# Graph transformer in fp32: scores on four row groups and four banks shared with the transposes

### What does this kernel compute?

```python
nx = _ln(x, ln1_g, ln1_b)
q, k, v = nx @ wq + bq, nx @ wk + bk, nx @ wv + bv          # 8 heads of 32
bias = jnp.where(adj_matrix > 0, 0.1 * edge_attr_matrix * adjf, -jnp.inf)[:, None]
scores = jnp.einsum('bhqd,bhkd->bhqk', q, k) / np.sqrt(HD) + bias
attn = jax.nn.softmax(scores, axis=-1)
x1 = residual + (einsum(attn, v) @ wo + bo)
x = x1 + gelu(_ln(x1, ln2_g, ln2_b) @ w1 + b1) @ w2 + b2
# second layer
q, k, v = x @ Wq.T + bq, x @ Wk.T + bk, x @ Wv.T + bv
scores = jnp.where(mask, MASK_VAL, jnp.einsum('bhnd,bhmd->bhnm', qh, kh))
pros = jax.nn.softmax(scores, axis=-1)
z = z_init = vh
for _ in range(4):
    z = 0.9 * jnp.einsum('bhnm,bhmd->bhnd', pros, z) + 0.1 * z_init
y = x + h_prime                                              # z with the heads side by side
return (y - mu) / jnp.sqrt(var + LN_EPS) * gamma + beta
```

### Which lines change?

One issue of scores now makes all four rounds of a pair, into four banks, with the row group as the innermost loop; before, an issue made two rounds and alternated between two row groups. The transposes of the probabilities lose their own two banks and go into the same four banks, after VectorE has read the scores out of them; the next scores wait until ScalarE has copied the transposes. In attention the transposed probabilities have four SBUF buffers instead of two. The program order of one period is written anew for all engines in both phases (the order lists are left out of the diff). At the start of attention the folding of the norm's shift into the biases is cut into smaller parts, the statistics of group 1 and the residual of group 0 are taken earlier, and one period falls away; at its end the MLP's first four products are issued early, instead of two. In the hop phase the product with the mask goes to SBUF as before and reads one of the four banks.

```diff
--- before.py
+++ after.py
@@ -187,11 +187,14 @@
                 act.wait_ge(m_t_ready, g * 2 + half + 1)
                 nc.scalar.activation(xnT[0][:, half, :], tr[half][:, :], ACT.Copy).then_inc(m_hi_ready, 1)
 
+        def split_low_half(dve, g, half, hi_ready, lo_ready):
+            dve.wait_ge(hi_ready, g * 2 + half + 1)
+            nc.vector.tensor_tensor(xnT[1][:, half, :], tr[half][:, :], f32(xnT[0][:, half, :]),
+                                    ALU.subtract).then_inc(lo_ready, 1)
+
         def split_low(dve, g, hi_ready, lo_ready):
             for half in range(KH):
-                dve.wait_ge(hi_ready, g * 2 + half + 1)
-                nc.vector.tensor_tensor(xnT[1][:, half, :], tr[half][:, :], f32(xnT[0][:, half, :]),
-                                        ALU.subtract).then_inc(lo_ready, 1)
+                split_low_half(dve, g, half, hi_ready, lo_ready)
 
 
...
@@ -223,15 +226,14 @@
 
             return transpose, feature_major, node_major
 
-        def score_rounds(score_banks, qT, kT, pair, first):
+        def score_pair(score_banks, qT, kT, pair):
 
             for j in range(PAIR):
                 cols_ = slice((PAIR * pair + j) * N, (PAIR * pair + j + 1) * N)
                 for half in range(KH):
-                    for b in range(2):
-                        r = first + b
+                    for r in range(ROUNDS):
                         last = nc.tensor.matmul(
-                            score_banks[b][:, (2 * j + half) * N:(2 * j + half + 1) * N],
+                            score_banks[r][:, (2 * j + half) * N:(2 * j + half + 1) * N],
                             qT[D * r:D * (r + 1), half, cols_], kT[D * r:D * (r + 1), half, cols_],
                             start=True, stop=True)
             return last
...
                 least = [sb(s, f"least{i}", [128, PAIR, H]) for i in range(2)]
-                probsT = [sb(s, f"probsT{i}", [128, 4 * N]) for i in range(2)]
+                probsT = [sb(s, f"probsT{i}", [128, 4 * N]) for i in range(4)]
                 sums = [sb(s, f"sums{i}", [128, PAIR, KH]) for i in range(2)]
                 shares = [sb(s, f"a_shares{i}", [128, PAIR, KH]) for i in range(2)]
                 attT = tuple([sb(s, f"attT{i}_{p}", [128, PAIR, KH * N], F32R) for i in range(2)]
                              for p in ("hi", "lo"))
-                score_bank, pt_bank, lin = bank[0:2], bank[2:4], bank[4:6]
+                score_bank, lin = bank[0:4], bank[4:6]
                 pv_bank, wo_bank = bank[6], bank[7]
 
...
                 cv_wide = raw_weight(KH, 128)
-                fold_bank, bo_bank = pv_bank, pt_bank[1]
-                fold_at = {"wq": 0, "wk": KH, "wv": 2 * KH}
+                fold_bank = {"wq": pv_bank, "wk": score_bank[2], "wv": score_bank[2]}
+                bo_bank = pv_bank
+                fold_at = {"wq": 0, "wk": 0, "wv": KH}
                 cols_loaded = sem("cols_loaded")
                 rows_loaded = sem("rows_loaded")
...
@@ -449,23 +453,27 @@
                             pe.wait_ge(proj_copied, g * 4 + chunk - 3)
                             node_major("v", chunk - 6)
 
-                    def scores(g, issue):
-                        if issue == 0:
+                    def scores(g, pair):
+                        if pair == 0:
                             pe.wait_ge(proj_copied, g * 4 + 4)
-                        if g > 0 or issue > 0:
-                            pe.wait_ge(round_masked, g * SLOTS + issue * 2)
-                        score_rounds(score_bank, qT[g % 2], kT[g % 2], issue // 2, issue * 2 % ROUNDS)\
-                            .then_inc(scores_ready, 1)
+                        if g > 0:
+                            pe.wait_ge(pt_copied, (g - 1) * SLOTS + 4 * pair + 4)
+                        elif pair:
+                            pe.wait_ge(round_masked, ROUNDS)
+                        score_pair(score_bank, qT[g % 2], kT[g % 2], pair).then_inc(scores_ready, 1)
 
                     def transpose_probs(g, unit):
+
                         graph, half = unit // 2, unit % 2
                         pair = graph // PAIR
                         if unit % 4 == 0:
                             pe.wait_ge(normalised, g * SLOTS + ROUNDS * pair + ROUNDS)
-                        if g > 0 or unit > 1:
-                            pe.wait_ge(pt_copied, g * SLOTS + unit - 1)
+                        if (g, pair) == (GROUPS - 1, 1):
+                            pe.wait_ge(pt_copied, g * SLOTS + unit - 3)
+                        else:
+                            pe.wait_ge(round_masked, g * SLOTS + ROUNDS + unit + 1)
                         for c in range(4):
-                            last = nc.tensor.transpose(pt_bank[unit % 2][:, c * N:(c + 1) * N],
+                            last = nc.tensor.transpose(score_bank[unit % 4][:, c * N:(c + 1) * N],
                                                        probs[pair][:, graph % PAIR, 4 * half + c, :], ident[:, :])
                         last.then_inc(pt_ready, 1)
...
-                                v[g % 2][:, graph, h * D:(h + 1) * D], probsT[unit % 2][:, c * N:(c + 1) * N],
+                                v[g % 2][:, graph, h * D:(h + 1) * D], probsT[unit % 4][:, c * N:(c + 1) * N],
                                 start=True, stop=True, tile_position=(0, D * c))
...
@@ -519,7 +527,7 @@
                                 for k in range(KH):
                                     b = COLS["ln1_b"].start + k
                                     last = nc.tensor.matmul(
-                                        fold_bank[:, c:c + 1], raws[name][:, k, m * 128:(m + 1) * 128],
+                                        fold_bank[name][:, c:c + 1], raws[name][:, k, m * 128:(m + 1) * 128],
                                         cols[:, b:b + 1], start=(k == 0), stop=(k == KH - 1))
                             last.then_inc(folds_ready, 1)
...
@@ -536,85 +544,91 @@
                     pe.wait_ge(consts_ready, 2)
                     for chunk in range(7):
                         if chunk == 2:
-                            fold_norm_shift(("wk", "wv"))
+                            fold_norm_shift(("wk",))
+                        if chunk == 4:
+                            fold_norm_shift(("wv",))
+                        if chunk == 6:
+                            fold_value_shift()
                         if chunk in (2, 4, 6):
                             pe.wait_ge(w_split, KH * (chunk // 2))
                         project(0, chunk, first=True)
-                    fold_value_shift()
 
                     for t in PERIODS:
-                        if 0 <= t - 1 < GROUPS:
-                            weigh(t - 1, 5)
...
@@ -661,64 +675,64 @@
 
                     def copy_probs(g, unit):
                         act.wait_ge(pt_ready, g * SLOTS + unit + 1)
-                        if g > 0 or unit >= 2:
-                            act.wait_ge(pv_ready, g * SLOTS + unit - 1)
-                        nc.scalar.activation(probsT[unit % 2][:, :], pt_bank[unit % 2][:, :], ACT.Copy)\
+                        if g > 0 or unit >= 4:
+                            act.wait_ge(pv_ready, g * SLOTS + unit - 3)
+                        nc.scalar.activation(probsT[unit % 4][:, :], score_bank[unit % 4][:, :], ACT.Copy)\
                             .then_inc(pt_copied, 1)
 
                     for chunk in range(6):
-                        if chunk == 2:
-                            act.wait_ge(col_biases_ready, 2)
+                        if chunk in (2, 4):
+                            act.wait_ge(col_biases_ready, chunk // 2 + 1)
...
@@ -751,13 +765,13 @@
                             dve.wait_ge(bias_ready, g + 1)
                         if r == 0 and g > 0:
                             dve.wait_ge(pt_ready, (g - 1) * SLOTS + 4 * pair + 4)
-                        wait_apart(dve, scores_ready, g * 4 + slot // 2 + 1, dve_waits)
+                        wait_apart(dve, scores_ready, g * 2 + pair + 1, dve_waits)
                         for j in range(PAIR):
                             for half in range(KH):
                                 h = r + 4 * half
                                 last = nc.vector.tensor_tensor_reduce(
                                     out=probs[pair][:, j, h, :],
-                                    in0=score_bank[slot % 2][:, (2 * j + half) * N:(2 * j + half + 1) * N],
+                                    in0=score_bank[r][:, (2 * j + half) * N:(2 * j + half + 1) * N],
                                     in1=bias[par][:, PAIR * pair + j, :], scale=1.0, scalar=LEAST_START,
                                     op0=ALU.add, op1=ALU.min, accum_out=least[pair][:, j, h:h + 1])
...
@@ -836,19 +850,23 @@
                                 out=lo[:, k, :], in0=raws[name][:, k, :], scalar=gain,
                                 in1=f32(hi[:, k, :]), op0=ALU.mult, op1=ALU.subtract).then_inc(w_split, 1)
 
```

(164 more changed lines are left out.)

363 lines of the change are left out of this document (166 added, 197 removed).

### What does the profiler show before the change?

One profiled execution on the slowest core, in us unless ns is written; L12 is line 12 of the kernel. 1 busy time (PEld: TensorE's weight loads), 2 busy tenths in 40 slices (PEclk: granted clock), 3 DMA queues, 4 the chain that ended last, 5 costly groups with the idle time before them and its releaser, 6 DMA issues. The chain is left out here.

```text
span 1281.1 us, 36899 instructions
## 1 busy us (share of the span) xinstructions
PE 1239.4 (97%) x13372; PEld 1083.9 (85%) x13372; DVE 1028.5 (80%) x3874; ACT 819.5 (64%) x2787; POOL 643.8 (50%) x551
## 2 busy tenths in 40 slices
PE   5899999999999999999999999999999999999995
PEld 5778888888887899999999999888888888888884
DVE  5688988888886677677676774889899999999996
ACT  1588888888888222322222322888888888888883
POOL 4578687787773112111121120666666556666663
PEclk9799999999999999999999999999999999999999
DMA  5101101001000000000000000001000100001001
GB/s 183 35 27 41 36 27 51 27 26 51 27 2 2 25 1 0 0 0 0 0 0 0 0 0 18 18 12 33 27 27 27 42 28 27 27 27 35 19 19 43
DMA packets 15180, 31.79 MB, mean 25 GB/s; under 512 B 1584, under 2 KB 4400, under 8 KB 15024
## 3 DMA queue, kind: packets, MB, share of 16 engines
q1 hardware_dynamic: 12336, 25.96, 6.2%
q10 hardware_dynamic: 2688, 3.81, 0.8%
HBM read 21.38 MB, written 8.39 MB: 23 GB/s over the span
## 5 line engine op out<-in xcount | busy, mean ns | idle before, releaser
L1041 ACT ACTIVATE hid<-bank,b_folded 128x512 f32<-128x512 f32 x128 | 88.2, 691 | 247.5 <-PE bank L174 247.5
L656 ACT ACTIVATE probs<-probs,least 128x128 f32<-128x128 f32 x512 | 198.7, 396 | 34.0 <-DVE least L758 34.0
L1216 POOL TENSOR_TENSOR h_probs<-h_probs,shares 128x512 f32<-128x512 f32 x128 | 133.3, 1042 | 163.7 <-DVE shares L1557 163.5
L1433 ACT ACTIVATE h_probs<-h_probs,h_least 128x128 f32<-128x128 f32 x512 | 198.7, 398 | 4.5 <-DVE h_least L1545 4.3
L387 POOL TENSOR_TENSOR probs<-probs,a_shares 128x512 f32<-128x512 f32 x128 | 131.9, 1042 | 90.5 <-DVE a_shares L785 87.9
L1011 PE MATMUL bank<-w_hi,hid_hi 128*128 128x256 f32 x512 | 146.1, 285 | 1.8 <-DVE hid_lo L1062 1.8
L1060 DVE CAST hid_hi<-hid 128x512 fp32r<-128x512 f32 x128 | 85.3, 666 | 77.6 <-ACT hid L1041 77.6
L1011 PE MATMUL bank<-w_hi,hid_lo 128*128 128x256 f32 x512 | 145.2, 284 | 0.0
L1011 PE MATMUL bank<-w_lo,hid_hi 128*128 128x256 f32 x512 | 145.2, 284 | 0.0
L1300 PE MATMUL bank<-h_probsT,z 128*32 128x128 f32 x4096 | 125.8, 274 | 5.4 <-DVE z L1571 3.8
L1545 DVE CUSTOM_DVE_ANT_0 h_probs<-h_probs,fill 128x128 f32<-128x128 f32 x512 | 125.1, 302 | 3.4 <-DVE h_probs L1534 3.3
(11 more groups left out here) (139 smaller groups left out, 3670.1 us busy)
## 6 DMA issues: line engine op xcount, KB each, us to landing
xin<-x_in SPq DMA_DIRECT2D x16, 512.0 KB, 3.7
out<-y SPq DMA_DIRECT2D x32, 256.0 KB, 2.0
adj_sb<-adj_in SPq DMA_DIRECT2D x16, 256.0 KB, 4.1
h_adj_sb<-adj_in SPq DMA_DIRECT2D x16, 256.0 KB, 3.0
acts<-w ACTq DMA_DIRECT2D x2, 1024.0 KB, 11.1
rows<-vec_rows ACTq DMA_DIRECT2D x1, 640.0 KB, 6.5
acts<-wq ACTq DMA_DIRECT2D x1, 256.0 KB, 4.7
acts<-wk ACTq DMA_DIRECT2D x1, 256.0 KB, 5.0
```

The costliest lines, as they stand in the source:

```text
L656: last = nc.scalar.activation(probs[pair][:, j, h, :], probs[pair][:, j, h, :], ACT.Exp, scale=-1.0, bias=least[pair][:, j, h:h + 1], accu ...
L1041: nc.scalar.activation(hid[m % RING][:, :], bank[m % RING][:, :], ACT.Gelu, bias=b1_folded[:, m:m + 1]).then_inc(gelu_done, 1)
L1216: nc.gpsimd.tensor_tensor(part, part, shares[slot % 2][:, :, :].unsqueeze(3) .broadcast_to([128, PAIR, KH, N]), ALU.mult).then_inc(normali ...
L1433: last = nc.scalar.activation(probs[pair][:, j, h, :], probs[pair][:, j, h, :], ACT.Exp, scale=-1.0, bias=least[pair][:, j * H + h:j * H + ...
```

### How long did it take before?

| | |
|---|---|
| time, median of 3 runs | 1283.39 us (1282.77 to 1283.92) |
| profiled execution, its own time | 1282.92 us |
| its span | 1281.1 us |
| TensorE matmul busy | 1239.4 us (97%) |
| VectorE busy | 1028.5 us (80%) |
| ScalarE busy | 819.5 us (64%) |
| GpSimd busy | 643.8 us (50%) |
| mean granted TensorE clock | 0.988 of full speed |

### Faster or slower?

The kernel now needs 2.5% less time.

The kernel after takes 1251.98 us (1250.84 to 1252.82, 4 runs) against 1283.66 us before: ratio 0.9752, 95% interval 0.974 to 0.9763, or 31.7 us less. The forecast was 1245 us.

What follows compares the result with a forecast made beforehand. TensorE was taken to set the pace in both phases with scores until VectorE, 12 to 20 us behind per 160 us, binds. 1283 - 45 + 10 - 3 = 1245 us, between 1222 and 1284 us in 8 cases of 10.

Steps and rivals of the forecast that it cites:

- Scores at 29 ns: Score products in both phases: some 29 ns each instead of about 58 ns if four row groups work side by side.
- the strongest case against the forecast: Score products held by weight loads, TensorE gains nothing, shared banks cost about 0.5 us per pair: some 1310 us; slower 0.16.
- 45 us of use out of a ceiling of 59: 2048 score products: ceiling 59 us saved on TensorE, 45 us taken, since weight loads may not overlap fully.
- VectorE's slack covers it in attention, and only just in the hop phase: Both phases: VectorE, 12 to 20 us behind TensorE per 160 us, leaves room for the 45 us, barely in hops.
- 10 us returned as waits of the ring of four banks: Scores in both phases: each issue waits for all copies of the pair before, giving back about 10 us.
- 3 us at the ends: Other order at the ends, where TensorE is busy 22.62 of the first 40 us: may bring 3 us.
- TensorE sets the pace, by a busy time of 159.75 and 160.00 of 160 us: Attention and hop phase: TensorE almost always busy, so work taken off it shortens the period until VectorE binds.

### Why was the prediction right?

The main cause of the measured outcome is that score products on four row groups cost TensorE 29 ns each instead of 58 ns: with every score product made twice, all else as in the kernel after, it took 1294.32 us instead of 1251.98 us, so the fast scores bring 42 us. The other half of the change, the new program order with the banks shared between scores and transposes, costs 10.5 us against the kernel before. 42 less 10.5 is the 31.7 us measured.

Below, a period is the time from the first exponential of one group of four graphs to that of the next, averaged over those of the 14 between the second and the sixteenth group in which the granted clock of TensorE was full.

- **Scores at 29 ns.** The prediction set this as what four row groups give if they work side by side as four column groups do, whose products came 24 ns apart. It held: 32 products take 1.17 us, where 16 took 1.16 us. In both kernels the products of one row group start 0.11 us apart; four row groups now do so where two did. The weight loads (190 ns each, as before) did not hold them back, on which the strongest case against the forecast had rested. The Trainium skill's page "TensorEngine Tiling (Array Packing)", section "Key Properties", says that different tiles can load weights and multiply in parallel; the trace agrees, with four loads and four products in step.
- **45 us of use out of a ceiling of 59.** The prediction took 45 us as what TensorE gives up and let VectorE's slack cover all of it. TensorE gave up more: 57 us against the scores made twice, and 69 us against the kernel before, since a pair also has one issue fewer (64 products in one issue cost 1.99 us, 32 on two row groups in two issues 2.18 us). The weight loads, for whose sake the term had been cut from 59 to 45 us, cost nothing. But only 42 us of the 57 became time, since other engines and the order held the rest. So the term came out near 42 us by two errors that cancel, which is luck.
- **VectorE's slack covers it in attention, and only just in the hop phase.** For the hop phase this was close: VectorE is busy there for 151.42 of 160 us and now sets the pace by a small lead. With 1.9 us of TensorE work a group taken away a period stayed (27.44 against 27.50 us); with 1.9 us of VectorE work a group taken away (its last two steps done on 32 of 256 columns) a period fell by 0.37 us, and TensorE had no gap left. In attention what counted was not VectorE's amount of work but its order: the residual, which releases the next load of x, had come late, so that VectorE waited 11.2 us for x between 120 and 360 us, with outputs behind it that TensorE waited 6.0 us for. The residual moved ahead of two steps took the kernel to 1239.94 us, 13 us faster than the change as made; some 4 us of this lie in two periods in which the granted clock was higher as well.
- **10 us returned as waits of the ring of four banks.** The size was right (10.5 us), the place only in part. With every score product made twice a period is 0.3 us longer than in the kernel before, in both phases, 4 us in each. The filling and emptying of the phases, which the prediction did not count here, gives 3.9 us back in attention and takes 6.4 us more in the hop phase, whose order now runs over two periods more. Waits of the ring are seen in the hop phase of the kernel after: 0.5 us a period in which VectorE waits for scores that now come for four banks at once, and as much for the exponentials. How the 10.5 us divide between ring and order was not measured.
- **3 us at the ends.** As a sum this term failed, and its parts are larger than the term: in the kernel after, filling and emptying is 5.5 us shorter than before in attention and 4.8 us longer in the hop phase, and the MLP takes as long as before.
- **TensorE sets the pace, by a busy time of 159.75 and 160.00 of 160 us.** In the hop phase this was right: with 1.9 us of TensorE work a group taken out of the kernel before (256 products of the value projections in each phase, 0.12 us apart), a period fell by 1.84 us. In attention it was half right: a period at full clock fell by 1.0 to 1.1 us there. A busy row without gaps did not tell the two apart; a likely reason is that a matmul's record runs on for some 0.28 us, so that it can cover a short wait of the next one.

### What carries over to other kernels?

Products with a short contraction are worth spreading over all row groups at once, with the row group innermost and a bank for each, if the banks can be found: here that halved their time. When an engine's time falls by 69 us, ask of every phase which engine comes next and what its program order makes it wait for: here 13 us hung on a residual that stood too late in its queue and released a load too late. To split a change that mixes a faster step with a new order, run the new kernel with the faster step done twice. Before a phase of two runs is compared, look at the granted clock of its stretches: with less TensorE work in the kernel before, attention as a whole gave back 1.5 us, and its periods at full clock some 1 us each.

### What did the runs show of the hardware?

A half on two row groups followed by a half on the other two took 1.72 us, not twice the 1.16 us of one half: the second half began while the first still ran. All four row groups in turn took 1.17 us for the same 32 products, so the order within an issue still counts: 0.55 us a pair to the next instruction (1.65 against 1.10 us), where the two separate issues of before cost 1.08 us more (2.18 us). The Trainium skill's page "TensorEngine Tiling (Array Packing)", section "PSUM Bottleneck", warns that after a faster TensorE the emptying of PSUM may bind; this case agrees in part: in the hop phase VectorE, at 151.42 of 160 us and with the emptying of the score banks among its work, took over by 0.37 us a period, but the work whose removal showed this was not the emptying of PSUM.
